# A one-launch transformer layer: the first stage reordered, two loads moved to a second queue, epsilon folded into the variance, a residual product moved to the warm-up

## The chip, the cores and the metric

The kernel runs on the 8 cores of one Trainium2 chip. Each core takes four of the 32 batches (256 tokens, two tiles of 128) and holds all the weights; the cores do not talk to each other. The time is the device time of the slowest core in microseconds. A core has TensorE (PE, with its weight loads as PEld), VectorE (DVE), ScalarE (ACT), GpSimd (POOL) and SyncE (SP), and 16 DMA engines.

## The reference

```
x = x + cross_attention(layernorm(x), ctx, ctx)        # one head of width 512, keys of width 256
x = x + block(layernorm(x))                            # normed q, k, v; 16 heads of linear attention; MLP of 2048, gelu
x = x + experts(layernorm(x))                          # 8 experts, gates by 8 Sinkhorn rounds, top 8 tokens each

def layernorm(x): return (x - mean(x)) / sqrt(var(x) + 1e-5)
cross_attention:  q = xWq + bq;  k = ctx Wk + bk;  v = ctx Wv + bv;  softmax(q k^T) v
```

x is (32, 64, 512) and ctx (32, 512, 256), all fp32.

## The kernel before

**The first stage, cross attention.** x is loaded in two tiles of 128 tokens (`res`), normed and transposed into `xT`. Products of full precision are made of three products of fp32r numbers: a "high" part, rounded to fp32r, and a "low" part, the rest. High by high, high by low and low by high are added up in PSUM. So every weight is loaded as a **unit** of 128x1024 (512 KB) into one of 8 slots of `stage`; ACT casts it to its high half (`highs`, L554); POOL or DVE subtracts to get its low half (`lows`, L406); both halves lie in one of the 8 slots of `ring`. Units are numbered: 0 and 1 are the query weights of the cross attention, 2 its key weights, 3 its value weights, 4 and 5 Wq of the block, 6 and 7 its Wk, 8 and 9 its Wv, and so on.

The key weights are applied to the queries, not to the context: `aT` = Wk q (in banks 0 and 1), and the scores are `aT` times `ctxT` (L1246). The key's bias enters as one number per query, `s0` = q.bk, which `by_key_bias` makes with matmuls of two columns (L1231), half of them before unit 2's matmuls and half behind. DVE adds `s0` to the row maximum and takes the difference for the exponent (L803 to L810). Then come the exponent (L587), transposes of the probabilities, `probs_context` (probabilities by context, L1259), `attended_copy` (L598; its tile prints as `aT`, whose memory it takes over), transposes of that, and the value product with unit 3 (L1171, `oT`). The first part of the residual sum for tile 0 is a product of the identity and x (L1275), between the transposes of the probabilities and `probs_context(0)`.

**The second stage.** `x1`, the sum, is normed and transposed for both tiles, then projected with units 4 to 9. TensorE's order is Q(0) with units 4 and 5, K(0) with 6 and then 7 (the transposes of tile 1 lie between the two), Q(1), K(1), V(0), V(1). Here (0) and (1) are the token tiles, and each projection is twelve matmuls of 128x512. Q(1) needs `norm_high("x1", 1)`, the cast of tile 1's transposes by ACT.

**What sets the order.** Every engine's program is written out by hand and runs in that order; semaphores are all that ties the engines together. ACT's order decides most here. After `attended_high(0)` it has `highs(6)` (units 4, 5, 6), then `attended_copy(1)`, `attended_high(1)`, `norm_high("x1", 0)`, `highs(8)` (units 7 and 8), `norm_high("x1", 1)`, `highs(9)`. A cast waits until its unit has landed, and all that stands behind it on ACT waits with it.

**Loads.** All are issued by SP, in this order: x tile 0, x tile 1, the identity (64 KB in 512-byte rows), units 0 and 1, `cols`, unit 2, `ctxT` (2 MB), unit 3, half of `ctx` (1 MB), the other constants (470 KB), four small bias rows (after a wait on the transposes of x), the other half of `ctx`, units 4 to 7, `rows` (2 MB), unit 8, and so on. **Norms.** DVE's `bn_stats` (six numbers a row: two groups of count, mean, squares) and `bn_aggr` give mean and variance; POOL adds epsilon in one instruction (L473, `var_eps`) and takes the power -0.5 in the next (L475).

**Warm-up.** TensorE begins with eight matmuls of zeros (L1120) and, once x tile 0 is there, two fp32 products of x by itself (L1213), whose result nobody reads, then the transposes of x, and one more such product.

## Time and profile before

| | us |
|---|---|
| median of 3 runs | 173.9 (172.0 to 174.75) |
| the profiled execution | 172.77 |
| its span on the slowest core (core 1) | 170.9 |
| spans of the eight cores | 166.8 to 170.9 |
| TensorE busy on core 1 | 158.5 (93% of the span) |
| DVE, ACT, POOL busy | 107.5, 68.7, 63.0 |
| in the chain that ended last: TensorE, DMA | 73%, 14% |

The profiled execution's own time is its span and 1.9 us more. The chain that ended last is followed back from the last instruction to what released each step. Most of it is TensorE's own work in order; the 14% of DMA are one piece, the landing of a weight unit in the first 36 us. On all eight cores the DMA engines are busy from 2 us to about 60 us without a pause.

### The profile page before, as it was taken

How to read it: one execution, taken by the hardware profiler on the slowest of the kernel's cores; microseconds unless marked ns; L12 is line 12 of the kernel's file. 1: busy time of each engine (PE TensorE's matmuls, PEld its weight loads, DVE VectorE, ACT ScalarE, POOL GpSimd, SP SyncE). 2: the span in 40 equal slices, each digit the busy share in tenths (PEclk: the TensorE clock that was granted, in tenths of full speed). 3: DMA queues.
4: the chain of work that ended last, by engine and by line, in shares of the span. 5: the costliest groups of instructions: out<-in, count | busy, mean ns of one | idle time of the engine just before them, and what ended most of it. 6: DMA issues, size and time to landing. Idle time of an engine off the chain costs nothing.

```text
span 170.9 us, 2747 instructions; the slowest of 8 cores (166.8 to 170.9 us)
## 1 busy us (share of the span) xinstructions
PE 158.5 (93%) x1039; PEld 126.2 (74%) x1039; DVE 107.5 (63%) x245; ACT 68.7 (40%) x127; POOL 63.0 (37%) x61
## 2 busy tenths in 40 slices
PE   7969989949999999997898999999999999998992
PEld 2549925538888789974788989998888867876471
DVE  1558244435689999738375866689755527567952
ACT  3092337643335661851907865386501122000130
POOL 1456064592289785947282160450001010000000
PEclk9999999996999999999999999999999999999999
DMA  4999999999999986060330348299995000000003
GB/s 120 232 342 292 353 330 313 373 331 303 335 345 344 327 249 232 1 235 11 127 125 12 115 133 278 81 314 265 312 369 217 0 4 0 0 0 0 4 0 123
DMA packets 8380, 32.24 MB, mean 189 GB/s; under 512 B 1064, under 2 KB 1448, under 8 KB 7856
## 3 DMA queue, kind: packets, MB, share of 16 engines
q1 hardware_dynamic: 8368, 32.07, 57.3%
q8 instruction: 8, 0.13, 0.3%
q14 instruction: 4, 0.03, 0.1%
HBM read 31.54 MB, written 0.52 MB: 188 GB/s over the span
## 4 chain that ended last, share of the span: by engine, by line
PE 73%; DMA 14%; DVE 4%; ACT 3%; issue 2%; SPq 1%; POOL 0%; DVEq 0%; ACTq 0%; POOLq 0%
PE banks L1171 37%; DMA stage<-in_weights 14%; PE banks L1149 12%; PE banks L1124 5%; PE banks L1362 4%; PE banks L1120 2%; PE banks L1514 2%; PE banks L1213 2%; PE banks L1535 1%; PE banks L1351 1%; PE banks L1500 1%; PE banks L1429 1%; PE banks L1160 1%; DVE area L771 1%; SPq L440 1%
## 5 line engine op out<-in xcount | busy, mean ns | idle before, releaser
L406 POOL TENSOR_TENSOR ring<-stage,ring 128x1024 fp32r<-128x1024 f32 x18 | 44.0, 2448 | 28.7 <-ACT ring L554 28.6
L554 ACT CAST ring<-stage 128x1024 fp32r<-128x1024 f32 x31 | 31.9, 1058 | 13.8 <-DMA stage<-in_weights 13.8
L1171 PE MATMUL banks<-ring,xT 128*128 128x512 f32 x120 | 30.6, 399 | 0.0
L1171 PEld LDWEIGHTS banks<-ring,xT 128*128 128x128 f32 x120 | 21.7, 188 | 4.1
L1171 PE MATMUL banks<-ring,gT 128*128 128x512 f32 x96 | 23.6, 394 | 0.0
L1149 PEld LDWEIGHTS banks<-xT,ring 128*128 128x128 f32 x168 | 20.8, 191 | 2.6 <-ACT ring L554 2.3
L1149 PE MATMUL banks<-xT,ring 128*128 128x256 f32 x168 | 21.2, 284 | 1.5 <-ACT xT L561 1.5
L1171 PEld LDWEIGHTS banks<-ring,gT 128*128 128x128 f32 x96 | 17.5, 188 | 3.3
L406 DVE TENSOR_TENSOR ring<-stage,ring 128x1024 fp32r<-128x1024 f32 x13 | 17.2, 1344 | 0.8 <-ACT ring L554 0.7
L696 ACT ACTIVATE area<-banks,cols 128x256 f32<-128x256 f32 x16 | 6.7, 472 | 12.1 <-PE banks L1149 10.8
L778 DVE TENSOR_TENSOR xT<-banks,xT 128x256 fp32r<-128x256 f32 x16 | 6.0, 418 | 7.0 <-ACT xT L561 6.8
L1149 PE MATMUL banks<-qT,ring 128*128 128x256 f32 x72 | 9.4, 286 | 0.0
L1149 PEld LDWEIGHTS banks<-qT,ring 128*128 128x128 f32 x72 | 8.8, 191 | 0.2 <-issue 0.2
L1003 DVE CAST gT<-area 128x512 fp32r<-128x512 f32 x8 | 4.2, 527 | 6.2 <-ACT area L696 6.2
L473 POOL TENSOR_SCALAR var_eps_y<-mv_y 128x1 f32<-128x1 f32 x2 | 0.4, 217 | 20.3 <-DVE mv_y L752 20.3
L561 ACT CAST xT<-banks 128x256 fp32r<-128x256 f32 x16 | 5.1, 382 | 6.8 <-PE banks L1124 6.8
L721 ACT COPY area<-banks 128x320 f32<-128x320 f32 x2 | 0.9, 426 | 14.7 <-PE banks L1500 14.7
L1171 PE MATMUL banks<-ring,kT 128*128 128x512 f32 x24 | 6.1, 396 | 0.0
L1120 PE MATMUL banks<-idle 128*128 128x512 bf16 x12 | 4.6, 548 | 1.2 <-DVE idle L785 1.2
L1004 DVE TENSOR_TENSOR gT<-area,gT 128x512 fp32r<-128x512 f32 x8 | 5.5, 692 | 0.3
L1160 PE MATMUL banks<-bias,quad_of 128*128 128x512 f32 x12 | 5.4, 468 | 0.0
L1124 PE MATMUL banks<-cst,area 128*128 128x128 f32 x32 | 5.0, 279 | 0.5 <-DVE area L756 0.3
(204 smaller groups left out, 256.3 us busy)
## 6 DMA issues: line engine op xcount, KB each, us to landing
stage<-in_weights SPq DMA_DIRECT2D x38, 512.0 KB, 10.7
area<-in_ctxT SPq DMA_DIRECT2D x1, 2048.0 KB, 14.6
area<-in_ctx SPq DMA_DIRECT2D x2, 1024.0 KB, 18.0
rows<-in_rows SPq DMA_DIRECT2D x1, 2048.0 KB, 27.5
rows<-in_weights SPq DMA_DIRECT2D x4, 512.0 KB, 9.8
area<-in_weights SPq DMA_DIRECT2D x2, 512.0 KB, 13.3
res<-in_x SPq DMA_DIRECT2D x2, 256.0 KB, 3.5
probs<-in_weights SPq DMA_DIRECT2D x1, 512.0 KB, 14.6
```

The source lines that it names most:

```text
L406: return eng.tensor_tensor(half(u, 1), stage[:, in_stage(u), :], half(u, 0).bitcast(fp32), ALU.subtract)
L554: act.copy(half(u, 0), stage[:, in_stage(u), :]).then_inc(hi_split, 1)
L561: act.copy(dst[:, 0, 2 * i:2 * i + 2, tile_cols(t)], split(bank(bk), DC)[:, 2 * i:2 * i + 2, :])\
L696: ins = act.activation(g32[:, u % 2, o, :], bank(H1_BANKS[u % 4])[:, o * TOK:(o + 1) * TOK], ACT.Gelu, bias=b1c[:, f:f + 1])
L778: dve.tensor_tensor(dst[:, 1, 2 * i:2 * i + 2, tile_cols(t)], split(bank(bk), DC)[:, 2 * i:2 * i + 2, :], dst[:, 0, 2 * i:2 * i + 2, tile_ ...
L1004: dve.tensor_tensor(gT[:, u % G_SLOTS, 1], g32[:, u % 2], gT[:, u % G_SLOTS, 0].bitcast(fp32), ALU.subtract)\
L1120: pe.matmul(bank(bk), idle[:, 0:P], idle[:, :], start=True, stop=True)
L1124: ins = pe.transpose(bank(bk)[:, k * P:(k + 1) * P], in_(k), ident)
L1149: ins = pe.matmul(outs[o], half(u, w)[:, at:at + P], x[:, l, k, :], start=(done[o] == 0), stop=(done[o] == len(PARTS) * DC - 1))
L1160: pe.matmul(out_, quad_of[:, q, :], bias[:, at:at + D], start=first, stop=False)
L1171: ins = pe.matmul(out_, x(l, k), half(u, w)[:, k * D:(k + 1) * D], start=(first and k == 0 and n == 0), stop=(last and k == 1 and n == len ...
L1362: ins = pe.matmul(bank(H1_BANKS[u])[:, o * TOK + t * P:o * TOK + (t + 1) * P], native(U_W1[u])[:, at:at + P], raw_T[:, t, k, :], start=(k ...
```

## The change

1. **Two loads move to ACT's queue.** ACT issues x tile 1 and the identity as its first instructions; SP issues x tile 0, then unit 0.
2. **Unit 0's high half is cast by DVE** after it has normed x (`first_high`), not by ACT. ACT begins with the casts of `xT`. The low part of the key bias (`bk_pair`) moves from DVE to POOL.
3. **`s0` behind the scores.** Unit 2's matmuls follow the query product at once, into banks 2 and 3 instead of 0 and 1. All eight small matmuls of tile 0 come before the scores and those of tile 1 behind the scores. On DVE, two instructions per tile become one, and the sums of tile 1 follow the maximum of tile 1.
4. **`ctxT` is loaded in two DMAs of 1 MB, one for each tile,** with runs of 4 KB a partition where the one DMA had 16 KB.
5. **ACT: unit 6 is cast after `attended_high(1)`,** not before `attended_copy(1)`.
6. **Epsilon in the variance:** `bn_aggr` is given a third group of numbers (0, 0, 512 x 1e-5) behind the six, so its variance holds epsilon. POOL's L473 goes, in all 14 norms. Two memsets of DVE at the start fill the group.
7. **The residual product** (identity by x, L1275) takes the place of one of the two warm-up products. It waits for the identity.

```diff
@@ SP: loads @@
             sp.dma_start(res[:, 0, :], d["x"][0]).then_inc(in_x[0], 16)
-            sp.dma_start(res[:, 1, :], d["x"][1]).then_inc(in_x[1], 16)
-            sp.dma_start(cst[:, 0:P], d["consts"][:, 0:P]).then_inc(in_ident, 16)
             unit(0)
             unit(1)
             sp.dma_start(cols[:, :], d["cols"]).then_inc(in_cols, 16)
             unit(2)
-            sp.dma_start(area[:, HALF:2 * HALF], d["ctxT"]).then_inc(in_ctxT, 16)
+            for t in range(T):
+                mine = slice(t * BPT, (t + 1) * BPT)
+                sp.dma_start(ctxT[:, :, mine, :], d["ctxT"].rearrange("p (c b k) -> p c b k", c=CC, b=BC)[:, :, mine, :])\
+                    .then_inc(in_ctxT[t], 16)
@@ POOL: rsqrt @@
-                v = edge(pool.tensor_scalar(var_eps[n][:, t:t + 1], mv[n][:, t, 1:2], LN_EPS, None, ALU.add))
-                pool.wait_ge(pool_chain, v)
-                pool.tensor_tensor(rstd[n][:, t:t + 1], var_eps[n][:, t:t + 1], minus_half[:, :], ALU.pow)\
+                pool.tensor_tensor(rstd[n][:, t:t + 1], mv[n][:, t, 1:2], minus_half[:, :], ALU.pow)\
@@ ACT @@
+            act.dma_start(res[:, 1, :], d["x"][1]).then_inc(in_x[1], 16)
+            act.dma_start(cst[:, 0:P], d["consts"][:, 0:P]).then_inc(in_ident, 16)
...
-            highs(0)
             norm_high("x", 0)
             norm_high("x", 1)
-            highs(2)
+            highs(1)
             act.wait_ge(in_cols, 16)
             act.copy(bk_pair[:, :, 0], col["x_bk"]).then_inc(vec_high, 1)
+            highs(2)
...
             attended_high(0)
-            highs(6)
+            highs(5)
             attended_copy(1)
             attended_high(1)
+            highs(6)
             norm_high("x1", 0)
             highs(8)
             norm_high("x1", 1)
@@ DVE @@
+            dve.memset(bn_all[:, :, :, 6:8], 0.0)
+            after(edge(dve.memset(bn_all[:, :, :, 8:9], D * LN_EPS)))
...
                 norm("x", t, xn[:, t, :], res[:, t, :])
+            wait_unit(dve, U_XQ)
+            dve.tensor_copy(half(U_XQ, 0), stage[:, in_stage(U_XQ), :]).then_inc(first_high, 1)
             norm_low("x", 0)
             norm_low("x", 1)
...
-                after(edge(dve.tensor_reduce(amax[:, t, 0:1], bank(6 + t), AX, ALU.max)))
-                after(edge(dve.tensor_tensor(amax[:, t, 1:2], amax[:, t, 0:1], s0[:, t:t + 1], ALU.add)))
-                dve.tensor_tensor(abias[:, t:t + 1], s0[:, t:t + 1], amax[:, t, 1:2], ALU.subtract)\
+                dve.scalar_tensor_tensor(abias[:, t:t + 1], amax[:, t, 0:1], s0_of[t], s0_of[t],
+                                         ALU.add, ALU.subtract, reverse1=True).then_inc(abias_ready, 1)
@@ TensorE @@
             keep_clock(8)
             pe.wait_ge(in_x[0], 16)
-            load_up(2)
+            load_up(1)
             pe.wait_ge(in_ident, 16)
+            pe.matmul(bank(4), ident, res[:, 0, :], start=True, stop=False)
             for t in range(T):
                 x_transposes("x", t, xn)
...
-            pe.wait_ge(vec_pairs, 1)
-            pe.wait_ge(qT_lo, 2)
-            by_key_bias(range(2))
             stationary(U_XK, ...)
-            by_key_bias(range(2, DC)).then_inc(s0_mm, 1)
-            pe.wait_ge(in_ctxT, 16)
+            pe.wait_ge(vec_pairs, 1)
+            by_key_bias(0)
             pe.wait_ge(aT_ready, 1)
             for t in range(T):
+                pe.wait_ge(in_ctxT[t], 16)
...
+            by_key_bias(1)
...
             probs_transposes(0)
-            pe.matmul(bank(4), ident, res[:, 0, :], start=True, stop=False)
             probs_context(0)
```

On ACT, around the casts of units 4 to 8 (`ring<-stage`), the program before reads as follows; `aT<-banks,rl` is `attended_copy`, `oT<-banks` is `attended_high`, and `xT<-banks` is `norm_high` of the second stage.

```order
L598 ACTIVATE aT<-banks,rl 128x256
L592 COPY pT<-banks 128x512
L602 CAST oT<-banks 128x2x128
L554 CAST ring<-stage 128x1024 x3
L598 ACTIVATE aT<-banks,rl 128x256
L602 CAST oT<-banks 128x2x128
L561 CAST xT<-banks 128x2x128 x2
L554 CAST ring<-stage 128x1024 x2
L561 CAST xT<-banks 128x2x128 x2
```

The changed program, same place:

```order
L605 ACTIVATE aT<-banks,rl 128x256
L599 COPY pT<-banks 128x512
L609 CAST oT<-banks 128x2x128
L561 CAST ring<-stage 128x1024 x2
L605 ACTIVATE aT<-banks,rl 128x256
L609 CAST oT<-banks 128x2x128
L561 CAST ring<-stage 128x1024
L568 CAST xT<-banks 128x2x128 x2
L561 CAST ring<-stage 128x1024 x2
L568 CAST xT<-banks 128x2x128 x2
```

One cast, unit 6's, has moved behind the two attended copies of tile 1. The two casts of units 7 and 8 stand where they stood: ahead of the last `xT` casts, those of tile 1.

On TensorE, the first stage before, from the zero products to the probabilities:

```order
L1120 MATMUL banks<-idle 128x512 x8
L1213 MATMUL banks<-res 128x512 x2
L1124 MATMUL banks<-cst,xn 128x128 x8
L1213 MATMUL banks<-res 128x512
L1149 MATMUL banks<-xT,ring 128x256 x48
L1231 MATMUL banks<-bk_pair,qT 128x2 x8
L1149 MATMUL banks<-qT,ring 128x256 x24
L1231 MATMUL banks<-bk_pair,qT 128x2 x8
L1246 MATMUL banks<-area,aT 64x512 x8
L1124 MATMUL banks<-cst,probs 128x128 x4
L1275 MATMUL banks<-res,cst 128x512
L1259 MATMUL banks<-area,pT 64x256 x8
```

The changed program, same place:

```order
L1133 MATMUL banks<-idle 128x512 x8
L1226 MATMUL banks<-res 128x512
L1232 MATMUL banks<-res,cst 128x512
L1137 MATMUL banks<-cst,xn 128x128 x8
L1226 MATMUL banks<-res 128x512
L1162 MATMUL banks<-xT,ring 128x256 x48
L1162 MATMUL banks<-qT,ring 128x256 x24
L1244 MATMUL banks<-bk_pair,qT 128x2 x8
L1257 MATMUL banks<-area,aT 64x512 x8
L1244 MATMUL banks<-bk_pair,qT 128x2 x8
L1137 MATMUL banks<-cst,probs 128x128 x4
L1271 MATMUL banks<-area,pT 64x256 x8
```

The first eight of the two-column matmuls have gone from between the query product and unit 2's, and eight stand behind the scores; the residual product has gone up into the warm-up.

## Rows read from the trace of the kernel before

**Rows 1.** Spans and mean granted clock of four cores.

```profile
core 1: 170.9 us, clock 0.990
...
core 4: 168.2 us, clock 0.997
core 5: 169.1 us, clock 1.000
core 6: 169.5 us, clock 0.989
```

**Rows 2.** Timeline of core 1, ACT (start, duration, what; in brackets idle before, releaser).

```profile
32.18 1.05 ACT L554 CAST ring<-stage 128x1024 fp32r<-128x1024 f32 x1 [0.61 <-DMA stage<-in_weights]
...
35.61 1.04 ACT L554 CAST ring<-stage 128x1024 fp32r<-128x1024 f32 x1 [2.38 <-DMA stage<-in_weights]
...
44.52 1.06 ACT L554 CAST ring<-stage 128x1024 fp32r<-128x1024 f32 x1 [3.95 <-DMA stage<-in_weights]
46.43 0.65 ACT L561 CAST xT<-banks 128x256 fp32r<-128x256 f32 x2 [0.85 <-PE banks L1124]
```

**Rows 3.** Timeline of core 1, TensorE, from the attended transposes to K(0) and Q(1).

```profile
37.08 0.44 PE L1124 MATMUL banks<-cst,aT 128*128 128x128 f32 x2 [2.47 <-ACT aT L598]
...
46.15 4.36 PE L1171 MATMUL banks<-ring,xT 128*128 128x512 f32 x18
```

**Rows 4.** Timeline of core 5, ACT: the cast of unit 8.

```profile
43.91 1.05 ACT L554 CAST ring<-stage 128x1024 fp32r<-128x1024 f32 x1 [4.98 <-DMA stage<-in_weights]
```

**Rows 5.** Timeline of core 5, TensorE: queries, attended transposes, end of K(0), Q(1).

```profile
11.28 5.99 PE L1149 MATMUL banks<-xT,ring 128*128 128x256 f32 x48 [2.31 <-ACT xT L561]
...
35.96 0.44 PE L1124 MATMUL banks<-cst,aT 128*128 128x128 f32 x2 [0.77 <-ACT aT L598]
...
43.43 1.63 PE L1171 MATMUL banks<-ring,xT 128*128 128x512 f32 x6
45.37 1.90 PE L1171 MATMUL banks<-ring,xT 128*128 128x512 f32 x6 [0.31 <-ACT xT L561]
```

**Rows 6.** Timeline of core 4, ACT: the cast of unit 8.

```profile
43.05 1.05 ACT L554 CAST ring<-stage 128x1024 fp32r<-128x1024 f32 x1 [5.21 <-DMA stage<-in_weights]
```

**Rows 7.** Timeline of core 4, TensorE: the start of Q(1).

```profile
44.51 3.28 PE L1171 MATMUL banks<-ring,xT 128*128 128x512 f32 x12 [0.54 <-ACT xT L561]
```

**Rows 8.** Timeline of core 6: TensorE at the query product.

```profile
11.13 6.04 PE L1149 MATMUL banks<-xT,ring 128*128 128x256 f32 x36 [2.26 <-ACT xT L561]
```

**Rows 9.** Timeline of core 6: ACT at unit 8.

```profile
43.91 1.05 ACT L554 CAST ring<-stage 128x1024 fp32r<-128x1024 f32 x1 [3.77 <-DMA stage<-in_weights]
```

**Rows 10.** Stretches of core 6: us, busy by engine, then granted clock, DMA share, GB/s.

```profile
13.00:14.00 1.00, 1.00 (x7) 1.00 (x6) 0.71 (x1) 0.97 (x2) 0.05 (x1) 0.50 0.93 213
```

**Rows 11.** The same for core 1: first loads, ctxT, units, after its idle.

```profile
2.00:3.00 1.00, 1.00 (x4) 0.44 (x3) 0.00 (x0) 0.01 (x1) 0.00 (x0) 1.00 0.89 299
...
12.00:14.00 2.00, 2.00 (x19) 2.00 (x18) 2.00 (x2) 1.00 (x2) 1.39 (x2) 1.00 1.12 254
...
30.00:32.00 2.00, 1.92 (x13) 1.12 (x12) 1.08 (x2) 1.57 (x3) 0.35 (x1) 1.00 1.05 389
...
38.00:40.00 2.00, 2.00 (x8) 1.74 (x7) 1.32 (x3) 1.02 (x3) 1.73 (x1) 0.50 0.97 311
```

**Rows 12.** Timeline of core 1, the first stage, all engines.

```profile
1.17 0.41 SPq L425 DMA_DIRECT2D res<-in_x  x1
...
8.85 1.04 ACT L554 CAST ring<-stage 128x1024 fp32r<-128x1024 f32 x1 [6.85 <-DMA stage<-in_weights]
...
10.86 5.99 PE L1149 MATMUL banks<-xT,ring 128*128 128x256 f32 x48 [1.46 <-ACT xT L561]
...
16.69 1.01 PE L1231 MATMUL banks<-bk_pair,qT 128*128 128x2 f32 x8
...
26.23 1.02 PE L1275 MATMUL banks<-res,cst 128*128 128x512 f32 x2
...
87.29 0.22 POOL L473 TENSOR_SCALAR var_eps_o<-mv_o 128x1 f32<-128x1 f32 x1 [0.60 <-DVE mv_o L752]
```

More of the change, by code:

```diff
@@ L265, in build @@
         RAW_BANK = 1
-        S0_BANKS = (3, 5)
-        XQ_BANKS, XK_BANKS = (0, 1, 6, 7), slice(0, 2)
+        S0_BANKS = (5, 1)
+        s0_of = [banks[:, b, 2:3] for b in S0_BANKS]
+        XQ_BANKS, XK_BANKS = (0, 1, 6, 7), slice(2, 4)
         Q_BANKS, K_BANKS, V_BANKS = (0, 4), (1, 5), (6, 2)
@@ L320, in build @@
             sem(n) for n in ("in_ident", "in_const", "in_cols", "in_rows", "in_bias"))
-        in_ctx, in_ctxT = [sem(f"in_ctx{t}") for t in range(T)], sem("in_ctxT")
+        in_ctx, in_ctxT = ([sem(f"{n}{t}") for t in range(T)] for n in ("in_ctx", "in_ctxT"))
         in_unit = [sem(f"in_unit{s}") for s in range(STAGES)]
         in_native = sem("in_native")
-        hi_split = sem("hi_split")
+        first_high, hi_split = sem("first_high"), sem("hi_split")
         lo_dve, lo_pool = sem("lo_dve"), sem("lo_pool")
@@ L750, in stats @@
             def stats(n, t, ap):
-                after(edge(dve.bn_stats(bn[n][:, t, :], ap)))
+                after(edge(dve.bn_stats(bn[n][:, t, 0:6], ap)))
                 dve.bn_aggr(mv[n][:, t, :], bn[n][:, t, :]).then_inc(mv_ready[n], 1)
@@ L800, in _ @@
                                          ALU.add, ALU.subtract).then_inc(qT_lo, 1)
-            dve.wait_ge(s0_mm, 1)
             for t in range(T):
-                dve.tensor_reduce(s0[:, t:t + 1], bank(S0_BANKS[t])[:, 0:2], AX, ALU.add).then_inc(s0_ready, 1)
-            dve.wait_ge(s0_ready, T)
-            for t in range(T):
+                if t == 0:
+                    dve.wait_ge(s0_mm, 1)
+                    dve.tensor_reduce(s0_of[0], bank(S0_BANKS[0])[:, 0:2], AX, ALU.add).then_inc(s0_ready, 1)
                 dve.wait_ge(sc_mm, t + 1)
-                after(edge(dve.tensor_reduce(amax[:, t, 0:1], bank(6 + t), AX, ALU.max)))
-                after(edge(dve.tensor_tensor(amax[:, t, 1:2], amax[:, t, 0:1], s0[:, t:t + 1], ALU.add)))
-                dve.tensor_tensor(abias[:, t:t + 1], s0[:, t:t + 1], amax[:, t, 1:2], ALU.subtract)\
-                    .then_inc(abias_ready, 1)
+                max_done = edge(dve.tensor_reduce(amax[:, t, 0:1], bank(6 + t), AX, ALU.max))
+                if t == 1:
+                    dve.wait_ge(s0_mm, 2)
+                    dve.tensor_reduce(s0_of[1], bank(S0_BANKS[1])[:, 0:2], AX, ALU.add).then_inc(s0_ready, 1)
+                after(max_done)
+                dve.wait_ge(s0_ready, t + 1)
+                dve.scalar_tensor_tensor(abias[:, t:t + 1], amax[:, t, 0:1], s0_of[t], s0_of[t],
+                                         ALU.add, ALU.subtract, reverse1=True).then_inc(abias_ready, 1)
             for t in range(T):
@@ L1224, in _, with by_key_bias @@
                            BY_PART if u == 0 else BY_OUTPUT)
-            def by_key_bias(chunks):
-                for t in range(T):
-                    for k in chunks:
-                        for l in range(2):
-                            ins = pe.matmul(bank(S0_BANKS[t])[:, 0:2], qT[:, l, k, tile_cols(t)], bk_pair[:, k, :],
-                                            start=(k == 0 and l == 0), stop=(k == DC - 1 and l == 1))
-                return ins
-            pe.wait_ge(vec_pairs, 1)
-            pe.wait_ge(qT_lo, 2)
-            by_key_bias(range(2))
-            stationary(U_XK, [banks[:, XK_BANKS][:, o, 0:TOK] for o in range(2)], qT, lambda l, k: pe.wait_ge((qT_hi, qT_lo)[l], k + 1), BY_INPUT)
-            by_key_bias(range(2, DC)).then_inc(s0_mm, 1)
-            pe.wait_ge(in_ctxT, 16)
+            def by_key_bias(t):
+                for k in range(DC):
+                    for l in range(2):
+                        ins = pe.matmul(bank(S0_BANKS[t])[:, 0:2], qT[:, l, k, tile_cols(t)], bk_pair[:, k, :],
+                                        start=(k == 0 and l == 0), stop=(k == DC - 1 and l == 1))
+                ins.then_inc(s0_mm, 1)
+            stationary(U_XK, [banks[:, XK_BANKS][:, o, 0:TOK] for o in range(2)], qT, lambda l, k: pe.wait_ge((qT_hi, qT_lo)[l], k + 1), BY_INPUT)
+            pe.wait_ge(vec_pairs, 1)
+            by_key_bias(0)
             pe.wait_ge(aT_ready, 1)
             for t in range(T):
+                pe.wait_ge(in_ctxT[t], 16)
                 for k in range(CC):
```

19 lines of the change are left out of this document (11 added, 8 removed).

## The prediction

> **What bounds the kernel now.** I began with the spans of all cores, since the time is that of the slowest. Core 1 ended last, at 170.9 us; its clock of 0.990 and core 6's of 0.989 say that TensorE ran a few microseconds at its lower level there [rows 1]. The chain that ended last has one long piece of DMA in it: the landing of unit 6, for which ACT stood 2.38 us, in core 1 at 35.61 [rows 2]. Behind that cast in ACT's program stands `attended_copy(1)`, and TensorE stood 2.47 us for it, until 37.08 [rows 3]. This is the stall that the change takes away. The question is what is late next.
>
> The answer is in the timelines of the other cores. In core 5 ACT stood 4.98 us for unit 8 and cast it at 43.91 [rows 4]; `norm_high("x1", 1)` is the next thing on ACT, and Q(1) waits for that: it began at 45.37, after a stop of 0.31 [rows 5]. That is 1.46 behind the landing. Core 4 has the same: the cast at 43.05 [rows 6], Q(1) at 44.51, after a stop of 0.54 [rows 7], again 1.46. From Q(1) to the end is 169.1 - 45.37 = 123.7 in core 5 and 168.2 - 44.51 = 123.7 in core 4 [rows 1, 5, 7]. So there is a **floor: landing of unit 8 + 1.46 + 123.7, that is landing + 125.2**. Core 6, with its landing at 43.91 [rows 9], has it at 169.1 and ended at 169.5 [rows 1]. Core 1, with 44.52 [rows 2], has it at 169.7 and ended at 170.9. Nothing that makes TensorE earlier before Q(1) gets below the floor; even core 1, which had the stall, is only 1.2 above it.
>
> **The change, part by part**, first for core 1, against its own span of 170.9 (the execution took 172.77, which is 1.1 below the median of 173.9).
>
> Start of the query product. ACT cast unit 0 at 8.85, and its `xT` casts came behind, so TensorE began at 10.86 [rows 12]. Now DVE casts the unit beside ACT's casts. The DVE cast is not in this trace at that size; if it takes ACT's 1.04 and the unit lands at the same time, TensorE starts at 9.9: -0.9. Bounds: 0 (DVE is late for it) and -1.4 (the unit lands earlier too).
>
> `s0`: eight matmuls of 1.01 us [rows 12] go from the path. They come back behind the scores, beside the wait for the exponent; there they and the missing cover of the residual product (1.02, moved to where a warm-up product of the same size was [rows 12]) give some back. An estimate of mine is 0.3, between 0 and 1.0. Together -0.7.
>
> ACT's order: unit 5's cast starts at 32.18 and ends at 33.2; unit 6's ended at 36.65 [rows 2]. TensorE would by then be 1.6 earlier, so at the latest from 33.2 the copy can go: 3.4 earlier. In addition the clock that fell after the stop comes back: core 1 took 46.15 - 37.08 = 9.07 from the attended transposes to the second half of K(0) [rows 3], core 5 43.43 - 35.96 = 7.47 [rows 5]: 1.6. Core 1 had begun Q(1) at 46.15 + 6 x 0.242 = 47.6 [rows 3]; it would now be there at 47.6 - 3.4 - 1.6 = 42.6.
>
> The other edits hide under the same floor: the key bias on POOL, the banks, the DVE instructions of `s0`, the split waits for `ctxT`. If this cover went, they would be worth some tenths, and unit 6's cast, which is now ahead of `norm_high("x1", 0)`, would hold that one until 36.6, about 0.4 late for Q(0). The two new DVE memsets lie in the wait for x tile 0.
>
> Now the **floor**. Q(1) may begin at 44.52 + 1.46 = 46.0. TensorE comes at 42.6, so 3.4 of the 5.0 gained are spent standing in front of Q(1), and core 1 gains 1.2 from 170.9 to 169.7.
>
> What moves the floor itself: (a) SP issues unit 0 and all behind it earlier by the two issues that went to ACT, one of them 0.41 long [rows 12], some 0.9 for both with their gaps. The DMA engines were busy already: a share of 0.89 from 2.00 to 3.00 [rows 11]. A stream that is busy without a pause does not end earlier because it was queued earlier. I take -0.4, between 0 and -0.9. The Trainium skill (DMA: Bandwidth & Descriptors, section on issuing engines that are not separate DMA queues) says that DMAs of several engines run on the same 16 DMA engines, and that issuing from more of them only saves the sequencer's time; taken at its most, that is the whole 0.9, and the sum would be 0.5 lower. (b) Epsilon: behind Q(1), POOL's instruction for the second `o` norm, 0.22 at 87.29 [rows 12], is on the path with its hand-over: -0.3, between 0 and -0.3. In the other 13 norms TensorE has other work or the floor lies behind. (c) `ctxT` in pieces of 4 KB: 0; see the rivals. So core 1 goes to 169.7 - 0.4 - 0.3 = 169.0, and core 5 and core 6 to 168.4.
>
> **The clock takes a part back.** After 2.47 us of standing, core 1's granted clock was 0.50 from 38 to 40 [rows 3, 11], the lower of the two levels, 1.2 GHz. After a stop of 2.26 before the query product core 6 fell to 0.50 too [rows 8, 10]; after 2.31 core 5 did not (its clock is 1.000) [rows 1, 5]. The new stop in front of Q(1) is 3.0 in core 1 (3.4 less the 0.4). In core 5, TensorE would have been there at 45.37 - 0.31 = 45.06; it is now 0.77 and 1.6 earlier, at 42.7, and stands 2.3. So a fall is as likely or likelier than in those three, and it comes while TensorE works without a gap, where all of its price counts. Price: 1.6 as in core 1, between 0 and 1.6. With it core 1 ends at 170.6, cores 5 and 6 at 170.0. As the slowest of eight counts, and several cores lie within a microsecond, one with a fall will mostly be the last: I take 170.4, that is **0.5 below** the profile's 170.9. With the 1.9 outside the span the like execution takes 172.3; carried to the median it is 173.4. The three runs and the profiled one have a mean of 173.4, so I put the forecast at 172.6, between the two.
>
> **Rivals.**
>
> (1) *The stream comes earlier than I think.* If unit 8 lands 1.5 us earlier than now and not 0.4, the floor goes to 167.9 and TensorE stands only some 2 us: without a fall, 169.8. The limit of this is TensorE's own gain of 5.0: 165.6 on core 1, 166.1 on core 5, some 168.0 with the time around it. For it: the engines moved only 254 GB/s in one early stretch against 389 later [rows 11], so there is something to get. Against: no bytes go, and SP gains 0.9 at most.
>
> (2) *The floor holds and the clock does not fall*: 169.0 + 1.9 = 170.9. For it core 5's stop of 2.31; against, that eight cores must all be spared.
>
> (3) *The other side: unit 8 lands later.* Place: `ctxT`, 2.1 MB ahead of it in the same stream, now in 512 pieces of 4 KB and not 128 of 16 KB, and x tile 1's packets now run against x tile 0's. Price: at 389 GB/s it takes 5.4, at 254 it takes 8.3 [rows 11]; a worsening of that size is 2.9 at most, and each microsecond later is one of the kernel. It decides from 0.5 on, since so much is left of the gain after the clock's fall; with 1.5 later the kernel takes 174.1 against 172.8. Against it: the stretch at 389 GB/s is one of units, whose pieces are 4 KB, and the one at 254 has `ctxT`'s 16 KB in it.
>
> That the change doesn't do what it says is a case of none: the stall at unit 6 goes with the order; it is that another takes its place.
>
> **How the numbers follow.** The forecast (floor and fall) 0.55, its own range 171.6 to 173.8; (2) 0.15, around 170.9; (1) 0.17, 168.0 to 170.2; (3) 0.13, 173.4 to 176. The three runs spread by 2.7 us, which lies over each of them. The range from 169.8 to 174.6 leaves out most of the lower half of (1) and the upper of (3). A measurement of this kernel tells about 2% from no change, that is below 170.4 or above 177.4. Faster by more: (1) and a little of (2), 0.21. Slower by more: 0.04. Within: 0.75.
>
> **What the profile afterwards would show.** Right: TensorE's stop at the attended transposes is gone, or under 1 us; ACT casts unit 8 between 43 and 44.5 as now; Q(1) begins 1.46 behind it on all cores, with a stop of 2 to 3 us before it that names ACT's `xT`; the clock falls to 0.50 behind it in some cores; from Q(1) to the end 123.4. Step by step: the query product at 9.5 to 9.9, the scores 1.5 to 2 earlier. Wrong, if unit 8's landing has moved by over a microsecond, if Q(1) starts at 43 or before, or if the rest behind Q(1) is not 123 to 125.

## The result

The changed kernel took **175.07 us** in the median of 10 runs (173.05 to 176.35); the kernel before, beside it in 10 runs, 171.97. The ratio is **1.013, interval 1.008 to 1.019**: 1.3% slower. I had forecast 172.6 in a range of 169.8 to 174.6; the sum behind it made the span 0.5 less than before. (The ratios and means here leave out the executions in which one half of the chip ran slower; where this left one or two, I give no ratio.) I also use the **mean span**: over the eight cores and all executions that are counted. It was 169.5 us before and 170.8 after, 1.3 more.

The profiled execution of the changed kernel took 174.44, with a span of 172.6 on core 4. Spans and granted clocks, to be held against [rows 1]:

```profile
core 1: 170.8 us, clock 1.000
...
core 4: 172.6 us, clock 1.000
core 5: 169.1 us, clock 1.000
core 6: 172.2 us, clock 0.990
```

The slowest core lost no clock. Its ACT and TensorE, in the timeline (start, duration, what; idle before and releaser in brackets), answer to [rows 2, 3]:

```profile
35.33 0.47 ACT L605 ACTIVATE aT<-banks,rl 128x256 f32<-128x256 f32 x1 [1.56 <-PE banks L1271]
...
46.44 1.04 ACT L561 CAST ring<-stage 128x1024 fp32r<-128x1024 f32 x1 [7.30 <-DMA stage<-in_weights]
47.39 0.64 ACT L568 CAST xT<-banks 128x256 fp32r<-128x256 f32 x2
```

```profile
35.85 0.44 PE L1137 MATMUL banks<-cst,aT 128*128 128x128 f32 x2
...
47.90 2.37 PE L1184 MATMUL banks<-ring,xT 128*128 128x512 f32 x8 [2.70 <-ACT xT L568]
```

The stop at the attended transposes is gone: they have no bracket now. The next thing late is what the prediction named, unit 8, with 2.70 us of standing in front of Q(1), which begins 1.46 behind the landing (47.90 - 46.44). But two numbers moved. Unit 8 is cast at 46.44, where core 4 had it at 43.05 [rows 6]; over all cores of the two profiled executions the mean start of that cast went from 43.2 to 44.6. And from Q(1) to the end it is now 172.6 - 47.90 = 124.7, not 123.7. The first of the two differences is larger than the usual one: the profiled execution of before had a mean span of 168.6, where the mean of its executions is 169.5, while that of the changed kernel (170.9) is an ordinary one. Of the 1.3 us of mean span 1.0 is the second number, so that some 0.3 are left for the landing (an estimate from these means).

**The second number** is in core 5, on three engines:

```profile
50.56 0.56 POOL L477 TENSOR_TENSOR rstd_q<-mv_q,minus_half 128x1 f32<-128x1 f32 x1
51.07 2.41 POOL L409 TENSOR_TENSOR ring<-stage,ring 128x1024 fp32r<-128x1024 f32 x1
...
51.36 2.17 DVE L897 TENSOR_TENSOR pm<-probe,cst 128x32 f32<-128x32 f32 x1
53.45 0.75 DVE L773 SCALAR_TENSOR_TENSOR banks<-banks,mv_q,rows 128x512 f32<-128x512 f32 x1
...
55.04 0.66 PE L1137 MATMUL banks<-cst,area 128*128 128x128 f32 x4 [0.81 <-DVE area L779]
```

The multiply `pm<-probe,cst`, 32 columns on DVE (I call it pm), takes 2.17 us. Before it took 0.19 on every core. It ends when POOL's low cast ends (51.07 + 2.41 = 53.48), and TensorE stands 0.81 for DVE behind it. In core 1 of the kernel before, the order of the two was the other way round, by 0.16 us:

```profile
54.20 0.19 DVE L884 TENSOR_TENSOR pm<-probe,cst 128x32 f32<-128x32 f32 x1
...
54.36 2.41 POOL L406 TENSOR_TENSOR ring<-stage,ring 128x1024 fp32r<-128x1024 f32 x1
```

POOL's chain lost the epsilon instruction (0.22, with its hand-over about 0.3, [rows 12]), and two such chains, those of k and q, stand ahead of this cast, so POOL's cast now starts 0.25 to 0.29 ahead of the multiply on all eight cores. The Trainium skill (SBUF — State Buffer, section on the two separate sides of SBUF) says that a DVE instruction with two SBUF inputs contends with a GpSimd instruction that reads SBUF, and that whichever starts first holds the shared port pair for its whole length. The trace agrees: 0.19 when DVE is first, 2.17 when POOL is, and then the multiply ends 0.05 behind POOL's cast.

**The first stage** is late too. Core 1, whose query product began at 10.86 before [rows 12]:

```profile
0.74 0.40 ACTq L550 DMA_DIRECT2D res<-in_x  x1
1.17 0.46 ACTq L551 DMA_DIRECT2D cst<-in_consts  x1
...
6.50 2.08 PE L1226 MATMUL banks<-res 128*128 128x512 f32 x2 [1.72 <-DMA res<-in_x]
9.63 2.08 PE L1232 MATMUL banks<-res,cst 128*128 128x512 f32 x2 [1.05 <-DMA cst<-in_consts]
...
9.68 0.69 DVE L802 CAST ring<-stage 128x1024 fp32r<-128x1024 f32 x1
...
14.04 6.20 PE L1162 MATMUL banks<-xT,ring 128*128 128x256 f32 x47
```

The list of DMA issues has the landing of the identity (last column, median us from issue), in core 1 before:

```profile
cst<-in_consts SPq DMA_DIRECT2D x1, 64.0 KB, 4.8
```

and in core 1 after:

```profile
cst<-in_consts ACTq DMA_DIRECT2D x1, 64.0 KB, 8.4
```

On ACT's queue it took 6.5 to 8.4 us, on SP's 2.9 to 5.2. TensorE stands for x and for the identity, in some cores the clock falls there, and the query product begins at 10.8 to 14.0 (mean 12.2) where it had begun at 9.6 to 11.3 (mean 10.7).

### The profile page after: what moved, and what is told of

Read it like the earlier page. It is cut to its first block, busy times and chain, and to the rows that moved or that the text cites. A ratio compares the mean times of both kernels' runs of the same rounds, so it can differ in the third digit from the quotient of the medians.

```text
span 172.6 us, 2730 instructions; the slowest of 8 cores (169.1 to 172.6 us)
## 1 busy us (share of the span) xinstructions
PE 159.2 (92%) x1037; PEld 125.2 (73%) x1037; DVE 107.2 (62%) x245; ACT 67.5 (39%) x126; POOL 60.6 (35%) x48
## 4 chain that ended last, share of the span: by engine, by line
PE 62%; DMA 20%; DVE 6%; issue 3%; SPq 3%; ACT 2%; DVEq 0%; ACTq 0%
PE banks L1184 27%; DMA stage<-in_weights 17%; PE banks L1162 12%; PE banks L1373 7%; DMA cst<-in_consts 4%; PE banks L1137 4%; PE banks L1525 2%; DVE area L779 2%; DVE banks L773 2%; SPq L425 2%; PE banks L1546 1%; PE banks L1362 1%; PE banks L1232 1%; PE banks L1511 1%; PE banks L1440 1%
## 5 line engine op out<-in xcount | busy, mean ns | idle before, releaser
L409 POOL TENSOR_TENSOR ring<-stage,ring 128x1024 fp32r<-128x1024 f32 x18 | 43.7, 2432 | 29.5 <-ACT ring L561 28.2
L561 ACT CAST ring<-stage 128x1024 fp32r<-128x1024 f32 x30 | 30.9, 1058 | 7.3 <-DMA stage<-in_weights 7.3
L1184 PE MATMUL banks<-ring,xT 128*128 128x512 f32 x120 | 31.2, 401 | 2.7 <-ACT xT L568 2.7
L704 ACT ACTIVATE area<-banks,cols 128x256 f32<-128x256 f32 x16 | 6.7, 472 | 12.1 <-PE banks L1162 10.8
L477 POOL TENSOR_TENSOR rstd_y<-mv_y,minus_half 128x1 f32<-128x1 f32 x2 | 1.1, 550 | 20.6 <-DVE mv_y L760 20.6
L759 DVE BATCH_NORM_STATS2 bn_all<-banks 128x6 f32<-128x512 f32 x9 | 6.2, 693 | 1.5 <-PE banks L1184 1.5
L759 DVE BATCH_NORM_STATS2 bn_all<-res 128x6 f32<-128x512 f32 x5 | 3.4, 686 | 4.6 <-DMA res<-in_x 4.5
```

Of the source, the lines that this page charges most:

```text
L409: return eng.tensor_tensor(half(u, 1), stage[:, in_stage(u), :], half(u, 0).bitcast(fp32), ALU.subtract)
L561: act.copy(half(u, 0), stage[:, in_stage(u), :]).then_inc(hi_split, 1)
L704: ins = act.activation(g32[:, u % 2, o, :], bank(H1_BANKS[u % 4])[:, o * TOK:(o + 1) * TOK], ACT.Gelu, bias=b1c[:, f:f + 1])
L759: after(edge(dve.bn_stats(bn[n][:, t, 0:6], ap)))
L1184: ins = pe.matmul(out_, x(l, k), half(u, w)[:, k * D:(k + 1) * D], start=(first and k == 0 and n == 0), stop=(last and k == 1 and n == len ...
```

## The experiments

**One part alone, on the kernel before.** Three suspects, and the prediction's remedy for the floor. "D" below is the time from ACT's `xT` cast of x1's tile 1 (0.5 ahead of Q(1)) to the end of the core's span: 124.1 to 124.6 before, 125.2 to 125.4 after.

Epsilon alone:

```diff
-v = edge(pool.tensor_scalar(var_eps[n][:, t:t + 1], mv[n][:, t, 1:2], LN_EPS, None, ALU.add))
-pool.wait_ge(pool_chain, v)
-pool.tensor_tensor(rstd[n][:, t:t + 1], var_eps[n][:, t:t + 1], minus_half[:, :], ALU.pow)
+pool.tensor_tensor(rstd[n][:, t:t + 1], mv[n][:, t, 1:2], minus_half[:, :], ALU.pow)
```

> The kernel before with the epsilon part alone (the third group of numbers for the aggregation, no add on POOL). Theory 'DVE behind POOL': the third-stage product pm<-probe,cst of DVE, 0.19 us before and 2.17 in the changed kernel for one of its two, falls inside a low cast of POOL because POOL begins that cast 0.3 us earlier; it takes about 2.2 us here too, TensorE waits some 0.8 for the normed keys, and from Q(1) to the end it is 124.7 and not 123.7: 1.0 us slower in all, ratio about 1.006. Rival 'epsilon is free': pm stays at 0.19 twice, 123.4 from Q(1) to the end, 0.3 us faster, ratio 0.998. The landing of unit 8 as before in both.

Measured: 1.008 [1.005, 1.012]; mean span 1.1 above before; pm 2.17 to 2.20 on all cores, D 125.1 to 125.3. The edit that takes an instruction out of 14 norms costs a microsecond by itself.

`ctxT` in two transfers alone:

```diff
-sp.dma_start(area[:, HALF:2 * HALF], d["ctxT"]).then_inc(in_ctxT, 16)
+for t in range(T): sp.dma_start(ctxT[:, :, mine, :], ...[:, :, mine, :]).then_inc(in_ctxT[t], 16)
```

> The kernel before with the split of ctxT alone (two DMAs of 1 MB in runs of 4 KB at a pitch of 16 KB a partition). Theory 'the runs cost the stream': the GB/s of both cores of a neighbouring pair fall while ctxT is read (10 to 18 us), unit 8 lands about 1 us later as a mean over the cores (43.2 before, 44.6 in the changed kernel), ratio about 1.006. Rival 'the queue costs it': the landing stays at 43.2 as a mean, ratio 1.000.

Measured: 1.0225 [1.019, 1.026]; mean span 2.1 above before; unit 8 cast at 46.05 in the mean; D 124.2 to 124.7, as before. This is more than the 1.006 expected and more than the whole change costs. Cores 1, 5 and 7 had 168 to 170 GB/s from 12 to 16 us, where no core before was under 264 there. Core 5 of this kernel (busy times, then granted clock, DMA share, GB/s):

```profile
12.00:16.00 4.00, 4.00 (x36) 4.00 (x35) 3.92 (x4) 2.07 (x5) 3.38 (x2) 1.00 0.85 169
```

The loads on ACT's queue alone:

```diff
 @block.scalar
+act.dma_start(res[:, 1, :], d["x"][1]).then_inc(in_x[1], 16)
+act.dma_start(cst[:, 0:P], d["consts"][:, 0:P]).then_inc(in_ident, 16)
```

> The kernel before with x tile 1 and the identity on ACT's queue alone. Theory 'the small packets wait their turn beside the units': the identity lands 6.5 to 8.5 us after its issue (2.9 to 5.2 before), so the transposes of x and with them all of the first stage begin 1 to 2 us later, and SP's bias loads behind that wait go out later too. Where unit 8's landing does not move, the end moves only on cores that TensorE limits: ratio 1.000 to 1.003. Rival 'the wait of SP starves the stream': unit 8 lands 1 us or more later, ratio 1.006 or more.

Measured: 1.006 [1.002, 1.010], above the 1.000 to 1.003 expected; mean span only 0.1 above before, the slowest core 1.0 above. Unit 8 was cast at 44.0 in the mean. The identity took 7.0 to 8.1 us again. So the late landing belongs to that queue; its cost in the mean is small. One of the two slowest cores of the profile, core 1, has the collision, with no epsilon edit: its clock was at the lower level from 47 to 50 us, DVE came later, and its D is 126.9 with fall and collision together, where the others have 124.2 to 124.7:

```profile
52.77 2.40 POOL L406 TENSOR_TENSOR ring<-stage,ring 128x1024 fp32r<-128x1024 f32 x1
52.85 2.37 DVE L884 TENSOR_TENSOR pm<-probe,cst 128x32 f32<-128x32 f32 x1
```

So the order of the two can tip without the epsilon edit, once something delays DVE by a quarter of a microsecond.

Unit 6 behind the attended copies, and unit 8's cast behind the second x1 halves, so that Q(1) has no landing in front of it:

```diff
-highs(6); attended_copy(1); attended_high(1); norm_high("x1", 0); highs(8); norm_high("x1", 1)
+highs(5); attended_copy(1); attended_high(1); highs(6); norm_high("x1", 0); highs(7); norm_high("x1", 1); highs(8)
```

> The kernel before with ACT's order alone: unit 6 cast after the attended copies, and, in addition, unit 8 cast behind norm_high of x1 tile 1 and not ahead of it. Theory 'floor by unit 8': Q(1) no longer starts 1.46 us behind the landing of unit 8 but as soon as TensorE is through with K(0), at 43 to 45 us on all cores; the slowest core gains 1 to 2.5 us, ratio 0.986 to 0.994. Rival 'no floor, the cores were limited by TensorE anyway': a gain on those cores alone that stood for unit 6, ratio 0.997 to 1.000. If unit 8 lands too late for V(0), the stop shows there.

Measured: 1.000 [0.998, 1.003], the rival's ratio and not the 0.986 to 0.994 of the theory; mean span 0.8 below. The `xT` cast is 1.1 earlier in the profile (43.15 against 44.24), but D rose to 124.6 to 126.4, as POOL now has unit 8's low cast in front of its `rstd_k`.

**The port, by itself.** All parts of the change but loads, `ctxT`, epsilon and residual product, with unit 8's cast behind as above:

```diff
 before + DVE's cast of unit 0, s0 behind the scores, ACT's order, bk_pair on POOL
-highs(8); norm_high("x1", 1)
+highs(7); norm_high("x1", 1); highs(8)
```

> The kernel before with what is left of the change once the loads on ACT's queue, the split of ctxT, the epsilon and the residual product are out: unit 0 cast by DVE, the sums for the key bias behind the scores, unit 6 behind the attended copies; and unit 8 cast behind norm_high of x1 tile 1. The two theories share that the core spans fall. 'The first stage gains and nothing stands behind it': the query product starts 1 us earlier, Q(1) at 42 to 43.5, from there 123.7 to the end, mean of the core spans 167.0 against 169.5, ratio 0.985 to 0.99. Rival 'the next units are late': TensorE stands for unit 7 or 8, or for a DVE product caught behind POOL, the mean stays above 168, ratio 0.995 to 1.0.

Measured: 1.013 [1.008, 1.018], a surprise: no epsilon edit in it, and as slow as the change. Its pm takes 2.14 to 2.22 on all cores, and D is 126.6 to 129.1. Here DVE was late, not POOL early: pm begins 0.23 to 0.28 behind POOL's cast. Core 5:

```profile
51.65 2.40 POOL L409 TENSOR_TENSOR ring<-stage,ring 128x1024 fp32r<-128x1024 f32 x1
...
51.89 2.21 DVE L895 TENSOR_TENSOR pm<-probe,cst 128x32 f32<-128x32 f32 x1
...
55.61 0.66 PE L1135 MATMUL banks<-cst,area 128*128 128x128 f32 x4 [1.33 <-DVE area L779]
```

DVE had started `area<-banks,rstd_k` 0.51 us behind POOL's result on all eight cores, where e4_floor did so after 0.11. Why is open.

So I took the collision away in that kernel with one wait. First in the epsilon kernel:

```diff
 rsqrt("q", 1)
+pool.wait_ge(pm_ready, 1)
 lows(12)
```

> The kernel with the epsilon part alone, and POOL waits for DVE's first pm product before it begins the low cast that covered it. Theory 'DVE behind POOL': pm takes 0.19 us twice, the wait of TensorE for the normed keys goes, from the cast of x1 tile 1 to the end 124.2 or less instead of 125.2: ratio 0.995 to 1.001 against the kernel before. Rival 'the loss is in the aggregation or in the memsets': pm is short and the 125.2 stay.

Measured, in one execution: pm 0.19 on all cores, D 123.9 to 124.5; so the epsilon edit without its collision is worth 0.1 to 0.2 in D, as far as one execution tells. Then in e5_rest:

```diff
 rsqrt("q", 1)
+pool.wait_ge(pm_ready, 1)
 lows(12)
```

> This is e5_rest (DVE's cast of unit 0, s0 behind the scores, ACT's order with unit 8's cast behind the x1 halves; loads, ctxT, epsilon and residual product as before) with one wait added: GpSimd starts its low cast behind the first pm multiply only when DVE has done that multiply. e5_rest measured 1.013 times before; in its trace pm took 2.14 to 2.22 us on all cores because it began 0.24 to 0.28 us behind GpSimd's low cast, and TensorE then waited 1.33 to 2.38 us for DVE at the tile-1 key transposes. Theory L (order of the two decides it): pm takes 0.19 us on all cores, the stop of 1.3 to 2.4 us behind it is gone, the distance from the x1 cast of tile 1 to the end falls from 126.6-129.1 to 124.6-126.4 as in e4_floor, mean core span from 171.2 to 168.5-169.5, ratio to before 0.995 to 1.005. Rival (the rest of e5_rest, such as its 0.5 us later DVE start at 48.98 or unit 9's landing, sets the time): the distance stays over 127 and the ratio stays above 1.01.

Measured: **0.995 [0.993, 0.998]**, from 1.013. Mean span 168.6 in place of 171.2, D 124.6 to 127.6. DVE's late start at `rstd_k` is still there (48.35 behind an idle of 0.85 in core 5), so the collision was what cost the time. Core 5:

```profile
51.27 0.19 DVE L896 TENSOR_TENSOR pm<-probe,cst 128x32 f32<-128x32 f32 x1
...
51.54 2.41 POOL L409 TENSOR_TENSOR ring<-stage,ring 128x1024 fp32r<-128x1024 f32 x1 [0.49 <-DVE pm L896]
```

One added wait makes this kernel 1.8% faster, and no work was removed.

**The transfer.** `ctxT` in two DMAs again, each half contiguous in memory:

```diff
-sp.dma_start(ctxT[:, :, mine, :], d["ctxT"].rearrange(...)[:, :, mine, :])
+sp.dma_start(ctxT[:, :, mine, :], d["ctxT"][t].rearrange(...))   # the host lays the halves out apart
```

> The kernel before with ctxT in two DMAs as in the split, but from a tensor whose halves lie each by itself, so that HBM is read without gaps (8 KB a partition, in runs of 4 KB on the side of SBUF as before). Theory 'the gaps in HBM cost': with no gaps the landing of unit 8 is back at 43 to 44 as a mean over the cores, ratio 0.998 to 1.003. Rival 'the 4 KB packets, or the second DMA, cost': it stays at 46, ratio 1.02.

Measured: 1.004 [0.998, 1.011] against e2's 1.0225; unit 8 cast at 43.7 in the mean, and 316 to 334 GB/s on every core from 12 to 16 us. Core 5:

```profile
12.00:16.00 4.00, 4.00 (x36) 4.00 (x35) 2.94 (x3) 2.06 (x5) 2.08 (x2) 1.00 1.01 318
```

So neither a second DMA nor its 4 KB pieces at the destination cost much; the gaps at the source, every second 4 KB of a row, do.

`ctxT` in one DMA in the changed kernel:

```diff
 after
+sp.dma_start(area[:, HALF:2 * HALF], d["ctxT"]).then_inc(in_ctxT, 16)
```

> The changed kernel with ctxT in one DMA again. Theory 'the parts add up': the split cost 2.1 us as a mean of the core spans when it stood alone, the changed kernel loses what is left of that, its landing of unit 8 goes from 44.6 to 43.5 or less and its mean span from 170.8 to 169.5 or less; ratio against the kernel before 0.995 to 1.004. Rival 'in the changed kernel the late queue of SP is what moves unit 8': the landing stays above 44.3, ratio 1.01 or more.

Measured, two executions: mean span 170.4, 0.4 below the change; unit 8 cast at 43.8 in the mean of the profile, between what theory and rival asked for; D 125.2 to 125.3 on six cores (pm 1.97 to 2.19). Too few to say more.

**Mending the change.** The three suspects out together:

```diff
 after, with ctxT in one DMA, x tile 1 and the identity on SP, and
+pool.wait_ge(pm_ready, 1)     # ahead of lows(12)
```

> The changed kernel with three of its parts mended: ctxT in one transfer, x tile 1 and the identity on SP's queue again, and GpSimd's low cast behind the first pm multiply. What is left of the change: epsilon in the variance, the residual product in the warm-up, DVE's cast of unit 0, s0 behind the scores, ACT's order. Theory (three causes add up: landing of unit 8 late through ctxT and ACT's queue, +1.0 through pm): distance from the x1 cast of tile 1 to the end 124.0 to 124.3 where unit 8's landing sets it, unit 8 landing at 43 to 43.8 in the mean, mean core span 167.8 to 168.8 against 169.5, ratio 0.990 to 1.000. Rival (one of the parts that are left, such as the residual product ahead of the transposes, costs the rest): query product starts above 11.5, and the ratio stays above 1.004.

Measured: 1.007 [1.003, 1.011], a miss. The query product begins at 9.8 in the mean and D is 124.0 to 124.1 in five cores, as foreseen. But unit 8 is cast at 44.2 in the mean, not at 43 to 43.8, and cores 3, 4 and 5 have D 125.3 to 125.7. Core 5 stood for unit 8 at Q(1), and its granted clock (last column but two) fell to the lower level behind it:

```profile
47.35 3.21 PE L1182 MATMUL banks<-ring,xT 128*128 128x512 f32 x7 [2.85 <-ACT xT L566]
```

```profile
46.00:48.00 2.00, 0.65 (x2) 0.34 (x2) 0.42 (x2) 2.00 (x4) 0.99 (x1) 0.88 1.10 369
48.00:50.00 2.00, 2.00 (x6) 1.56 (x6) 1.96 (x5) 0.42 (x1) 1.40 (x1) 0.50 0.97 322
50.00:52.00 2.00, 2.00 (x10) 1.60 (x9) 1.90 (x4) 0.00 (x0) 1.30 (x2) 0.76 1.02 344
```

This is the fall that the prediction priced at 1.6: here 1.3 to 1.7 above 124.0. How long TensorE stood does not settle it alone: core 3 fell after 1.68 us, core 6 did not after 2.28, nor core 4 of the changed kernel after 2.70.

The loads back on SP alone:

```diff
 after
-act.dma_start(res[:, 1, :], ...); act.dma_start(cst[:, 0:P], ...)
+sp.dma_start(res[:, 1, :], ...); sp.dma_start(cst[:, 0:P], ...)
```

> The changed kernel with x tile 1 and the identity on SP's queue again, ctxT still in two transfers and pm still behind GpSimd's low cast. Theory: identity lands after 3 to 5 us instead of 6.5 to 8.4, TensorE's wait at the residual product shrinks from 0.35-2.37 to under 0.5, the query product starts at 10.0 to 11.2 in the mean instead of 12.2, the span stays at unit 8's landing plus 126.2 (= 1.0 + 125.2), and since the ctxT halves still push unit 8 back, mean core span 170.3 to 171.0, ratio 1.006 to 1.016. Rival (the loads were the main cause of the late unit 8 in the changed kernel): unit 8 lands at 43.2 or less in the mean and the mean span is 169.4.

Measured, two executions: mean span 172.1, above the change and above the expectation. Identity after 3.1 to 4.7 us, as expected, query product at 9.5, earlier than expected; but unit 8 is cast at 45.8 in the mean, and four cores fell to the lower clock behind their stop at Q(1). TensorE is early and it buys nothing.

e4_floor with epsilon and the wait for pm:

```diff
 e4_floor + epsilon in the variance
+pool.wait_ge(pm_ready, 1)
```

> Before with four edits: unit 6's casts behind the attended copies, unit 8's cast behind the second x1 halves (both as e4_floor), epsilon in the variance, and GpSimd's low cast behind the first pm multiply. e4_floor had a mean core span 0.8 below before; its distance from the x1 cast of tile 1 to the end was 124.6 to 126.4, set by GpSimd's rsqrt of k behind unit 8's low cast. Theory: without the 0.3 us of the epsilon instruction in each GpSimd chain, and with pm at 0.19, that distance is 0.3 less (124.3 to 126), mean core span 168.2 to 168.7, ratio 0.992 to 1.001. Rival (the 0.27 us by which GpSimd's casts wait for pm cost as much as the epsilon instruction did): as e4_floor, 1.000.

Measured: 0.995 [0.992, 0.998]; D 124.3 to 125.1, mean span 168.1. Slightly better than expected in D, within the range in time.

**Four runs on what was still open.** The change with the wait for pm and nothing else:

```diff
 after
+pool.wait_ge(pm_ready, 1)
```

> The changed kernel with one wait added and nothing else: GpSimd's low cast starts behind the first pm multiply. Theory (the pm multiply behind GpSimd's low cast is the largest single cost of the change, 1.0 us on every core, and the loads, ctxT and clock hold the remaining third): pm takes 0.19 us, unit 8's landing to the end is 125.2 in place of 126.2, mean core span 169.8 against 170.8 of the change, ratio to before 1.003 to 1.011. Rival (the landing of unit 8 moves back by as much, since the runs of the change had it early by luck): the distance falls all the same, but the ratio stays above 1.011.

Measured: 1.013 [1.006, 1.020]. D fell to 124.0 to 124.3 on seven cores, as expected; the time did not move from the change's 1.013, and unit 8 was cast at 45.2 in the mean of the profile, 0.6 later than in the change's. That is the rival's outcome. The interval is wide, and 0.6% less is inside it; whether the landing moved back because of the wait or by chance I can't say.

`ctxT` in one DMA beside it:

```diff
 e13_after_dodge
+sp.dma_start(area[:, HALF:2 * HALF], d["ctxT"]).then_inc(in_ctxT, 16)
```

> The changed kernel with ctxT in one transfer and GpSimd's low cast behind the first pm multiply; x tile 1 and the identity on ACT's queue as in the change. Against e10_mended it differs by the two loads alone, against e13_after_dodge by ctxT alone. Theory (ctxT's rows of 4 KB with gaps slow the stream, also beside the loads on ACT's queue): mean span 0.4 to 1.2 below e13_after_dodge. On the loads: if ACT's queue costs in this kernel too, the mean span is above e10_mended's 169.94; if the later start of the query product is free because unit 8's landing is the floor, and spares TensorE the wait ahead of the second query product that brought e10_mended its clock falls, it is 169.3 to 169.6, with hardly a core at the lower clock at 46 to 50 us.

Measured: 1.002 [0.999, 1.004]; mean span 168.7 against e13's 170.2 on the same chip. So with the wait for pm in, the gaps cost **1.5 us** in the change's company, more than the 0.4 to 1.2 expected; with the collision left in, the two executions of e8_one_ctxT had 0.4. And with the loads on ACT's queue this kernel is not slower than e10_mended (its mean span is 0.2 below before, e10's 0.5 above): no core fell to the lower clock between 44 and 52 us, four fell between 6 and 16 us, ahead of the wait for unit 8, where it costs nothing.

The residual product back in its old place:

```diff
 e10_mended
-pe.matmul(bank(4), ident, res[:, 0, :], ...)   # in the warm-up
+pe.matmul(bank(4), ident, res[:, 0, :], ...)   # behind probs_transposes(0)
```

> e10_mended with the residual product back where it was (behind the first probs transposes), so of the change only epsilon, DVE's cast of unit 0, s0 behind the scores and ACT's order are left. e10_mended measured 1.0066 where 0.990 to 1.000 was expected: three cores had the lower clock from 46 to 50 us, behind a wait of 1.7 to 2.9 us for ACT's unit-8 cast ahead of the second query product, and their distance from the x1 cast to the end was 125.3 to 125.7 in place of 124.0. Theory F (TensorE comes to that wait the earlier, the longer it waits, and the clock falls): with 1.0 us more work between, the waits are about 0.5 to 1 us shorter, fewer cores fall there, ratio 0.998 to 1.006. Rival (the residual product has no part in it): ratio within 0.001 of 1.0066, as many cores fall.

Measured: 1.0045 [1.001, 1.008], two cores falling at 46 to 50 us instead of three (D 125.4 and 125.5). The stops at Q(1) were 1.4 us in the mean of the cores against e10_mended's 1.6, not 0.5 to 1 shorter. It points to the theory, but lies inside e10's interval: unclear.

And e10_mended with unit 8's cast behind the second x1 halves:

```diff
 e10_mended
-highs(8); norm_high("x1", 1)
+highs(7); norm_high("x1", 1); highs(8)
```

> e10_mended with unit 8's cast behind the second x1 halves, so that the second query product has no unit landing in front of it. Theory F: no wait of over 0.5 us there, no core at the lower clock from 46 to 50 us, distance from the x1 cast of tile 1 to the end 124.3 to 127 as in e9_rest_dodge (set by GpSimd's rsqrt of k behind unit 8's low cast), mean core span 168.0 to 168.7, ratio 0.992 to 0.998. Rival (the earlier start of the first stage brings a later unit 8 and costs by that, whatever ACT does): unit 8 lands later than in e12_best by over 1 us, and the ratio is above 1.000.

Measured: **0.989 [0.986, 0.993]**, 169.94 in the median against 171.78. Mean span 2.0 below before; no core at the lower clock before the last few microseconds, D 124.3 to 124.9. This beats both kernels, by 1.1% and some 2.4%. Core 5, ACT and then TensorE:

```profile
41.04 0.65 ACT L566 CAST xT<-banks 128x256 fp32r<-128x256 f32 x2 [4.79 <-PE banks L1136]
42.17 1.05 ACT L559 CAST ring<-stage 128x1024 fp32r<-128x1024 f32 x1 [0.48 <-DMA stage<-in_weights]
```

```profile
40.40 0.60 PE L1136 MATMUL banks<-cst,xn 128*128 128x128 f32 x4
40.76 4.36 PE L1183 MATMUL banks<-ring,xT 128*128 128x512 f32 x18
```

TensorE goes from K(0) into Q(1) with no stop: 18 matmuls in one group. Only now does the earlier first stage reach the end of the kernel: e12_best, which has the same edits and the old first stage, was 1.4 us of mean span below before, this one is 2.0 below. The one difference from e10_mended is where that cast stands, and it turns +0.5 us of mean span against before into -2.0: 2.4 us, more than I expected of it.

## Why the prediction was wrong

**Right: the floor.** Unit 8's landing plus 1.46 is where Q(1) begins, in the change too (46.44 and 47.90; core 5: 42.88 and 44.34), in seven of the eight cores. The stall at unit 6 went, another took its place, and what TensorE gained was spent in front of Q(1). It gained less than foreseen: the stops there were 0.4 to 2.7 us in six cores and none in two, where I expected 2 to 3, since the first stage began later. e16_mended_u8, which removes the landing from that place, shows it from the other side.

**Wrong: "Epsilon: -0.3, between 0 and -0.3".** It was +1.0 in D and +1.1 in mean span (e1_eps), and without the collision -0.1 to -0.2 (e6_dodge, one execution). This term moved 14 instruction chains on POOL by 0.3 and asked only who waits for POOL's result. What follows on POOL also starts sooner. The trace of before had both facts: pm 0.16 ahead of POOL's low cast, and in the first stage of core 1 a DVE operation of four columns held by POOL:

```profile
12.98 2.74 POOL L406 TENSOR_TENSOR ring<-stage,ring 128x1024 fp32r<-128x1024 f32 x1 [0.61 <-ACT ring L554]
13.38 2.36 DVE L795 TENSOR_TENSOR bk_pair<-cols,bk_pair 128x4 fp32r<-128x4 f32 x1
```

**Wrong: "`ctxT` in pieces of 4 KB: 0".** It cost 2.1 us of mean span alone, and 1.5 beside the other parts once the wait for pm was in. Rival (3) named the place, but its argument against, that units move at 389 GB/s in pieces of 4 KB, compared lengths only. Units lie in memory without gaps; these pieces don't, and e7_contig against e2_ctxT shows that this decides. Its chance of 0.13 was too low. The result of 175.07 lies in its range, but not for its reason alone: of the 1.3 us of mean span 1.0 shows in D, as the collision, which no rival named. Its rule that each microsecond of landing is one of the kernel held.

**Wrong: the two loads, "-0.4, between 0 and -0.9".** I priced what leaves SP and not what arrives on ACT. The identity lands 2 to 4 us later. Alone that costs little (+0.1 in the mean span, 0.6% in the time, part of it the collision in a core like e3_loads' core 1), since it ends in front of the same floor; the gain of 0.4 is not seen. The query product did not start 0.9 earlier but 1.5 later in the mean; where the loads are on SP (e10_mended) it is at 9.8, about the number forecast.

**The clock term** had the right price and the wrong place for this kernel. In the change the falls come at 8 to 14 us in four cores and at 26 to 32 in one, none behind Q(1), and the slowest core had none. With the loads back on SP the fall is where I put it (e10_mended, 1.3 to 1.7).

**The level.** I worked from an execution with a span of 170.9 and set the level by a mean of four executions of before, 173.4; ten runs gave 171.97. Against the 170.9 the forecast was 0.5 less; the result, by the ratio, is 2.3 more than the time before.

**Open: the sum.** Alone, epsilon cost 1.1 us of mean span, `ctxT` 2.1 and the loads 0.1. The reordered stage without collision and split is 0.2 below before (e14_loads_dodge). From there the collision's 1.0 and the split's 1.5 would make 2.3 above before, and the change is 1.3 above. So the parts don't add. With the split in, taking the collision away did not make the kernel faster (e13_after_dodge), and putting the loads back made it slower (e11_loads_back); in both unit 8 was cast later. How the stream's landing comes to depend on these is open.

## What to carry to other kernels

Before making an engine earlier, list what else starts earlier with it: where two neighbours on DVE and POOL are in an order that hangs on 0.2 us, one short instruction can take a whole long cast, and one wait that pins the order can pay for itself (1.8% in e5_rest's kernel, nothing in the changed one). Price a transfer by how its source lies in memory, gaps included, not by the length of its pieces. And a gain in front of a floor is worth nothing until the floor is moved; with the same first stage the kernel was 0.7% slower than before with the cast of unit 8 ahead of Q(1), and 1.1% faster with it behind.
